# Weighted sums of the sampled values move from GpSimd to VectorE, beside dense attention

## What was changed

Beside dense attention GpSimd keeps `pool_scores` and loses `pool_output`, with the signal that started it. VectorE, after computing the weights `a10`, now runs the branch that it had elsewhere: for each group of four heads a product of 128x1280 elements and a reduction over the ten rows. The products go to a tile of their own, `summed`, so that they share nothing with GpSimd's `prod`. The counts of steps change with it.

```diff
--- before.py
+++ after.py
@@ -480,13 +480,14 @@
     def __init__(self, t, table, qp_dram, idx_dram, wt_dram, out, first, tiles, sums_on_pool=False, into=None):
         HS, SS = self.HS, self.SS
         self.sums_on_pool, self.into = sums_on_pool, into
-        self.pool_steps, self.sums_done, self.a_done = t.sem("pool_steps"), t.sem("sums_done"), t.sem("a_done")
+        self.pool_steps, self.sums_done = t.sem("pool_steps"), t.sem("sums_done")
         self.table, self.drams, self.first, self.tiles = table, (qp_dram, idx_dram, wt_dram, out), first, tiles
         self.rows = [t.sb(f"rows{i}", [P, SS, 2 * PAIR]) for i in range(2)]
         self.idx = [t.sb(f"idx{i}", [P, SS], I32) for i in range(2)]
         self.wt = [t.sb(f"wt{i}", [P, SS, 2]) for i in range(2)]
         self.qp = [t.sb(f"qp{i}", [P, HS * HD]) for i in range(2)]
         self.prod = t.sb("prod", [P, HS // 2, 2 * NK5, HD])
+        self.summed = t.sb("summed", [P, HS // 2, 2 * NK5, HD]) if sums_on_pool else None
         self.s10, self.a10 = t.sb("s10", [P, HS, NK5, 2]), t.sb("a10", [P, HS, NK5, 2])
         self.s5, self.red = t.sb("s5", [P, HS, NK5]), t.sb("sred", [P, HS, 1])
         self.o = None if into else [t.sb(f"so{i}", [P, HS * HD]) for i in range(2)]
@@ -525,8 +526,6 @@
                 self.pool_scores(pool, *before)
             rows_of(j, u, SS // 2, SS)
             if before:
-                if self.sums_on_pool:
-                    self.pool_output(pool, *before)
                 store(*before)
 
         for u in range(2):
@@ -542,7 +541,6 @@
                 half(self.tiles - 1, u, False)
         if self.sums_on_pool:
             self.pool_scores(pool, self.tiles - 1, 1)
-            self.pool_output(pool, self.tiles - 1, 1)
         store(self.tiles - 1, 1)
         for u in range(2):
             if not self.into:
@@ -586,7 +584,7 @@
         HS, prod = self.HS, self.prod
         kv, _ = self.views(u)
         q = self.qp[u][:, :].rearrange("p (h d) -> p h d", h=HS)
-        self.psteps = Steps(pool, self.pool_steps, 22)
+        self.psteps = Steps(pool, self.pool_steps, 12)
         self.psteps.begin(2 * j + u)
         go = lambda ins: (self.psteps.did(ins), self.psteps.settle())
         pool.wait_ge(self.gathered[u], 16 * self.SS * j + 16 * self.SS)
@@ -603,32 +601,13 @@
             go(pool.tensor_tensor(self.s10[:, r, :, :].rearrange("p h k m -> p h (k m)"), prod[:, :, :, 0],
                                   prod[:, :, :, 1], ALU.add))
         pool.sem_inc(self.sums_done, 1)
-
-    def pool_output(self, pool, j, u):
-
-        HS, prod = self.HS, self.prod
-        kv, _ = self.views(u)
-        go = lambda ins: (self.psteps.did(ins), self.psteps.settle())
-        pool.wait_ge(self.a_done, 2 * j + (u + 1))
-        pool.sem_inc(self.passed, 1)
-        for h in (0, HS // 2):
-            r = slice(h, h + HS // 2)
-            go(pool.tensor_tensor(prod[:, :, :, :], kv[:, r, :, 1, :], self.a10[:, r, :, :].rearrange("p h k m -> p h (k m)")
-                                  .unsqueeze(3).to_broadcast([P, HS // 2, 2 * NK5, HD]), ALU.mult))
-            n = NK5
-            go(pool.tensor_tensor(prod[:, :, 0:n, :], prod[:, :, 0:n, :], prod[:, :, n:2 * n, :], ALU.add))
-            go(pool.tensor_tensor(prod[:, :, 0:2, :], prod[:, :, 0:2, :], prod[:, :, 2:4, :], ALU.add))
-            go(pool.tensor_tensor(prod[:, :, 0, :], prod[:, :, 0, :], prod[:, :, 1, :], ALU.add))
-            go(pool.tensor_tensor(self.o[u][:, h * HD:(h + HS // 2) * HD].rearrange("p (h d) -> p h d", h=HS // 2),
-                                  prod[:, :, 0, :], prod[:, :, 4, :], ALU.add))
-        pool.sem_inc(self.o_done[u], 1)
         self.psteps.end()
 
     def scores(self, dve, j, u):
 
         HS, s5, red, s10 = self.HS, self.s5[:, :, :], self.red[:, :, :], self.s10
         kv, w = self.views(u)
-        self.steps = Steps(dve, self.steps_sem, 8 if self.sums_on_pool else 16)
+        self.steps = Steps(dve, self.steps_sem, 12 if self.sums_on_pool else 16)
         self.steps.begin(2 * j + u)
         go = lambda ins: (self.steps.did(ins), self.steps.settle())
         q = self.qp[u][:, :].rearrange("p (h d) -> p h d", h=HS)
@@ -668,19 +647,17 @@
         go(dve.reciprocal(red, red))
         go(dve.tensor_tensor(s5, s5, red.to_broadcast([P, HS, NK5]), ALU.mult))
         go(dve.tensor_tensor(a10, w, s5.unsqueeze(3).to_broadcast([P, HS, NK5, 2]), ALU.mult))
-        if self.sums_on_pool:
-            dve.sem_inc(self.a_done, 1)
-        else:
-            if not self.into:
-                dve.wait_ge(self.o_free[u], j + 1)
-            o = self.into(j, u) if self.into else self.o[u][:, :]
-            for h in (0, HS // 2):
-                r = slice(h, h + HS // 2)
-                go(dve.tensor_tensor(self.prod[:, :, :, :], kv[:, r, :, 1, :], a10[:, r, :, :].rearrange("p h k m -> p h (k m)")
-                                     .unsqueeze(3).to_broadcast([P, HS // 2, 2 * NK5, HD]), ALU.mult))
-                go(dve.tensor_reduce(o[:, h * HD:(h + HS // 2) * HD].rearrange("p (h d) -> p h d", h=HS // 2),
-                                     self.prod[:, :, :, :].rearrange("p h s d -> p h d s"), X, ALU.add))
-            dve.sem_inc(self.o_done[u], 1)
+        if not self.into:
+            dve.wait_ge(self.o_free[u], j + 1)
+        o = self.into(j, u) if self.into else self.o[u][:, :]
+        prod = self.summed if self.sums_on_pool else self.prod
+        for h in (0, HS // 2):
+            r = slice(h, h + HS // 2)
+            go(dve.tensor_tensor(prod[:, :, :, :], kv[:, r, :, 1, :], a10[:, r, :, :].rearrange("p h k m -> p h (k m)")
+                                 .unsqueeze(3).to_broadcast([P, HS // 2, 2 * NK5, HD]), ALU.mult))
+            go(dve.tensor_reduce(o[:, h * HD:(h + HS // 2) * HD].rearrange("p (h d) -> p h d", h=HS // 2),
+                                 prod[:, :, :, :].rearrange("p h s d -> p h d s"), X, ALU.add))
+        dve.sem_inc(self.o_done[u], 1)
         self.steps.end()
```

## The computation

```python
# first layer, attention to the context, and self-attention inside its feed-forward block
x = x + _L0_xattn_ref(_layernorm(x, axis=-1), ctx_1024, ...)
x = x + _L0_ffn_ref(_layernorm(x, axis=-1), ...)
# second layer, sampled attention: B, M, D, H, NK = (4, 1024, 512, 16, 5)
loc_x = jnp.mod(ref + off + loc, sign_lens[:, None, None, None])
xg = loc_x / (key_len - 1) * 2.0 - 1.0
ix = ((xg + 1.0) * key_len - 1.0) / 2.0
x0 = jnp.floor(ix)
dx = ix - x0
i0 = x0.astype(jnp.int32)
i1 = i0 + 1
sk = 0.5 * (w0 * _gather_pad0(Kh, i0) + w1 * _gather_pad0(Kh, i1))
sv = 0.5 * (w0 * _gather_pad0(Vh, i0) + w1 * _gather_pad0(Vh, i1))
scores = jnp.einsum('bhqd,bhqkd->bhqk', Qh / math.sqrt(HD), sk)
attn = jax.nn.softmax(scores, axis=-1)
ctx = jnp.einsum('bhqk,bhqkd->bhqd', attn, sv)
```

## Where the time went without the edit

| | before |
|---|---|
| median of three runs | 4279.17 us (4277.47 to 4282.1) |
| the profiled execution | 4293.47 us, span 4291.8 us |
| mean granted clock | 0.892 |
| TensorE matmul busy | 3554.7 us (83%) |
| VectorE busy | 2219.3 us (52%) |
| ScalarE busy | 1385.0 us (32%) |
| GpSimd busy | 1617.9 us (38%) |

### Its profile

How to read it: one execution, slowest core, us unless ns; L and a number is a source line. 1 busy time by engine, 2 the same in 40 slices (tenths; PEclk the granted TensorE clock), 3 DMA queues, 4 the chain that set the end, 5 groups by cost and what they waited for, 6 DMA issues and landing times. The chain is left out here.

```text
span 4291.8 us, 41358 instructions
## 1 busy us (share of the span) xinstructions
PE 3554.7 (83%) x13568; PEld 1899.8 (44%) x13568; DVE 2219.3 (52%) x3664; ACT 1385.0 (32%) x1710; POOL 1617.9 (38%) x1602
## 2 busy tenths in 40 slices
PE   6997699999798899849999987877977754976976
PEld 5775533333376733323333325665323222433444
DVE  3222566656344455456555534756655654554543
ACT  1010145555312145503444442120442421331332
POOL 1111000000000000007788857664734756777750
PEclk9998789999898999978999997988988866997987
DMA  4444412220232322244333314442534436122110
GB/s 147 146 126 140 130 38 45 45 45 18 77 136 100 106 56 49 50 127 91 84 81 75 74 33 157 147 169 94 122 91 101 109 105 173 54 72 81 55 55 13
DMA packets 385640, 388.25 MB, mean 90 GB/s; under 512 B 241297, under 2 KB 248529, under 8 KB 385121
## 3 DMA queue, kind: packets, MB, share of 16 engines
q1 hardware_dynamic: 316512, 243.73, 20.9%
q0 software_dynamic: 55168, 136.70, 11.2%
q10 hardware_dynamic: 13824, 6.17, 0.6%
HBM read 285.49 MB, written 100.96 MB: 90 GB/s over the span
## 5 line engine op out<-in xcount | busy, mean ns | idle before, releaser
L964 DVE TENSOR_REDUCE cross_mx<-cross_ps_a 128x1 f32<-128x512 f32 x1024 | 659.7, 686 | 421.6 <-PE cross_ps_a L859 417.4
L560 POOL DMA_INDIRECT late_rows<-table,late_idx x640 | 653.8, 1022 | 278.0 <-issue 194.1
L936 ACT ACTIVATE cross_p<-cross_ps_b 128x1024 f32<-128x1024 f32 x512 | 524.4, 1024 | 533.1 <-PE cross_ps_b L883 530.0
L869 PE MATMUL cross_ps_o<-cross_p,cross_v 128*33 128x512 f32 x2048 | 548.3, 614 | 0.3
L1444 POOL IOTA pos_pos_i<- 128x320 int32 x2 | 1.7, 864 | 1313.0 <-POOLq L86 1313.0
L859 PE MATMUL cross_ps_a<-cross_kst,cross_qst 96*128 96x512 f32 x1024 | 372.8, 442 | 91.6 <-DVE cross_oT L1011 54.2
L883 PE MATMUL cross_ps_b<-cross_qst,cross_kst 97*128 97x512 f32 x1024 | 376.4, 449 | 4.8 <-PE cross_ps_o L869 4.8
L505 POOL DMA_INDIRECT cross_rows<-table,cross_idx x320 | 303.3, 948 | 197.6 <-DMA cross_idx<-idx 96.5
L171 PE MATMUL moe_m<-moe_wh,moe_xh 128*128 128x512 f32 x640 | 267.1, 417 | 85.7 <-DVE moe_lo L1325 31.0
L883 PEld LDWEIGHTS cross_ps_b<-cross_qst,cross_kst 97*128 97x128 f32 x1024 | 155.9, 191 | 394.4 <-issue 391.5
L859 PEld LDWEIGHTS cross_ps_a<-cross_kst,cross_qst 96*128 96x128 f32 x1024 | 203.9, 199 | 216.3 <-DVE cross_mx L964 117.2
(11 more groups left out here) (480 smaller groups left out, 5752.3 us busy)
## 6 DMA issues: line engine op xcount, KB each, us to landing
moe_raw<-in_L_ffn_W_experts SPq DMA_DIRECT2D x32, 1024.0 KB, 5.6
table<-ctx_kv POOLq DMA_DIRECT2D x32, 512.0 KB, 8.5
cross_kst<-k_hi SPq DMA_DIRECT2D x64, 256.0 KB, 4.9
moe_raw<-in_L_ffn_W_qkv SPq DMA_DIRECT2D x12, 1024.0 KB, 6.5
late_rows<-table,late_idx POOLq DMA_INDIRECT x640
v<-ctx_vo POOLq DMA_DIRECT2D x8, 1056.0 KB, 8.9
cross_v<-v SPq DMA_DIRECT2D x32, 264.0 KB, 6.4
ctx_x<-in_ctxT SPq DMA_DIRECT2D x8, 1024.0 KB, 5.5
```

What stands on the lines that cost most here:

```text
L560: pool.indirect_dma_start(self.rows[u][:, s, :], None, self.table.rearrange("(n a) -> n a", a=1), bass.IndirectOffsetOnAxis(self.idx[u][:, ...
L869: mm = pe.matmul(ps_o[u % 2][64 * i:64 * i + V1, :], v[u][:, s if KT == 1 else 2 * s + i, :], p[s % PR][:, i * HALF:(i + 1) * HALF], start ...
L936: act.activation(p[s % PR][:, :], ps_b[s % 2][:, :], ACT.Exp, scale=SCALE).then_inc(exp_done[s % 2], 1)
L964: dve.tensor_reduce(mx[:, a, i:i + 1], ps_a[i][:, :], X, ALU.max).then_inc(a_free[i], 1)
```

## Forecast, written ahead of the run

TensorE, in program order, waits for VectorE's row maxima. Cross-attention some 32 us later, less about 3 us of GpSimd's tail, plus 15 us in self-attention, gave +44 us: 4323 us, range 4298 to 4342 us.

## Timing with the edit

New time over old: 1.0122, so slower.

The change made the kernel slower: 4331.11 us (median of four, 4329.09 to 4338.08) against 4280.64 us for the kernel before, a ratio of 1.0122 with a 95% interval from 1.0104 to 1.0139. That is 50.5 us; forecast were 4323 us, or 44 us more than before.

The account below looks back on a forecast made before the run.

Parts of the forecast that it names:

- The main cause: Second cross-attention, mainly: VectorE's added products and sums cost more than the removed waits for GpSimd; whole kernel +44 us.
- The gain that the change brought: Second cross-attention: GpSimd's score sums come in time, so about 42 us lost over seven waiting half tiles go.
- The two rates named for it: Second cross-attention before the change: 281 matmuls in 80 us with a stall, 310 in the window without one.
- The price of the burst: Second cross-attention: VectorE evicts nothing for about 8.9 us, costing 10.6 us in each of seven half tiles, 74 us.
- The net in the cross-attention: Second cross-attention: 74 us lost against 42 us gained, so it ends some 32 us later, less about 3 us.
- GpSimd's tail: End of the second cross-attention: GpSimd's remaining work there shrinks, saving about 3 us.
- The self-attention: First part of the second self-attention: two half tiles each gain a gap with nothing in return, up to 21 us.
- the discount from 21 to 15: First part of the second self-attention: up to 21 us of loss expected, of which the forecast counted 15.
- The way to the other side: TensorE hides half of each burst at full clock: 4 us each, nine cost 36, about 4270 us; faster by over 0.2%: 0.09.

## Review

### Why the prediction was right, point by point

**The main cause.** Forecast were 44 us more, by a burst on VectorE that costs more than the waits it removes; measured were 50.5, and by this path. The change puts 7.7 us of work in one piece on VectorE, the engine whose row maxima TensorE waits for, and it does so for nine half tiles (128 queries, 8 heads) beside maxima. In the trace of the change VectorE took no maximum for 8.87 us; TensorE idled for 6.96 us, its next matmuls ran at the slower clock (a pair of 512 columns in 1.22 us instead of 0.73), and three steps that need 6.3 us took 16.86. Over the seven half tiles in the second cross-attention this cost about 74 us, more than the 43 us that the change gained there. With the weighted sums left out altogether the kernel took 4239.14 us, 92 us less than the change; the two profiled executions are 83.6 us apart, 66.3 in the second cross-attention and 17.1 in the first part of the second self-attention.

The same instructions put at four successive steps of the cross-attention took 4300.91 us, 30.2 below the change, though VectorE was busy for 54.1 us in 80 instead of 50.9. So some 30 of the 74 us are the price of the one piece. The amount of work is not free: in four pieces it still cost that stage about 43 us against undisturbed heads.

**The gain that the change brought.** It was forecast that GpSimd would no longer be late with the score sums, and that this was worth 42 us. The wait did go, from 29.6 to 1.8 us, and its worth was 43.1 us: so much longer than undisturbed were the seven heads of the kernel before in which VectorE waited. (The run without weighted sums shows only 35.8 us for it, since it kept a late half tile of its own, which cost 8.8 us.) That the term is so near is partly luck. The two rates named for it, 281 matmuls in 80 us against 310, are a loss of 7.5 us in 80, which over seven half tiles is more than 50 us, and no row led from there to 42; the real losses ran from 1.9 to 9.1 us for a half tile. The gain is one only if nothing as slow takes its place: with GpSimd's products kept and VectorE's added, the cross-attention took 679.8 us against 676.4 with the change. Once VectorE has the burst, the next half tile's scores come so late that GpSimd, busy as before, is on time. The slower of two loops sets the pace.

**The price of the burst.** Forecast were a gap of 8.9 us and a cost of 10.6 for each of seven half tiles, 74 us; measured were 8.87, 10.5 for the one on the timeline, and 74.1 for the seven heads, of which about 2 are the wait for GpSimd that the change left at the first half tile. The durations of the products (1.49 us) and sums (2.30 to 2.36) were those that the same shapes took on VectorE late in the kernel before. The cost of a gap could be read off the stall of before because it was the same kind of stop for TensorE, clock and all.

**The net in the cross-attention.** Forecast were +32 us, less 3 for GpSimd's tail, so +29; measured +30.5. The two terms held to about 1 us each, and the 3 us of the tail hardly showed: the heads alone differ by 31.0 us.

**The self-attention.** Forecast were up to 21 us for two half tiles, of which 15 were counted, with nothing gained in return, because GpSimd's sums were early there. They were: VectorE waits for none of them in the trace of before. Each burst cost 10.0 us: the two heads with one took 19.99 and 19.94 us from one negated maximum to the next, against 10.0 undisturbed. The stage as a whole grew by 17.1 us, since the smaller stops in it were 2.8 us less than before; these vary, for with the same instructions in this stage two other runs took 198.5 and 195.4 us where the change took 200.9. With this tile alone put back on GpSimd the kernel took 4311.22 us, 19.9 below the change. The kernel came out 6.5 us above the 44 that were forecast: 2 of them are here, where the discount from 21 to 15 rested on no row, 1.5 in the cross-attention, and 3 lie outside the two stages and were not located.

**The way to the other side.** That TensorE would hide half of a burst, for 4270 us, did not come about. TensorE works in program order with two tiles of maxima, and hid under 2 us of 8.87.

The Trainium skill, in "TensorE: Matmul & The Clock Gate", Part 1, gives TensorE two clock states, 1.2 and 2.4 GHz, the lower being the one that it falls to when idle. The trace agrees: after 6.96 us of idle time the matmuls were slower and the granted clock of 80 us was 0.94, while with the work cut into four pieces, where TensorE's longest stops were 1.3 us for a tile of maxima and 2.0 us for the negated maximum, it was 0.98. In the run without weighted sums a stop of 2.85 us was followed by 10 us at a granted clock of 0.50, the lower of the two.

### What to carry to other kernels

When an engine that works in order serves a loop of another engine in small pieces, price extra work by how long it keeps that service away at a stretch, less what the buffers between the two hold, and then look for a place to cut it: here the cut into four was worth 30 us and cost no instruction, and some 43 us of the work's price stayed. A late helper engine is worth unloading only as far as the next slowest loop; a run with the disputed work left out, and one with it done on both engines, tell the two apart. Check first that the run with the work left out is undisturbed, or its own stops are booked as the work's. And a stall that is in the trace already is a good price list for the one that a change will make, if it is about as long: before the change waits of 3.6 to 6.4 us cost 5.1 to 9.1 us, and in the run without weighted sums one of 3.4 us cost 8.8, with the slower clock behind it.

### What the runs showed of the hardware that was not expected

GpSimd's and VectorE's operations can hold each other up when both read two operands from SBUF. With the products on both engines, the trace shows:

```profile
2420.18 1.49 DVE L686 TENSOR_TENSOR cross_summed<-cross_rows,cross_a 128x1280 f32<-128x1280 f32 x1 [0.15 <-DVE cross_a L677]
2420.26 3.61 POOL L622 TENSOR_TENSOR cross_prod<-cross_rows,cross_a 128x1280 f32<-128x1280 f32 x1 [0.50 <-DVEq L679]
2421.70 2.35 DVE L688 TENSOR_REDUCE cross_spare<-cross_summed 128x128 f32<-128x1280 f32 x1
2423.95 1.53 POOL L625 TENSOR_TENSOR cross_prod<-cross_prod 128x640 f32<-128x640 f32 x1
2424.09 2.74 DVE L686 TENSOR_TENSOR cross_summed<-cross_rows,cross_a 128x1280 f32<-128x1280 f32 x1
...
2428.56 2.34 POOL L622 TENSOR_TENSOR cross_prod<-cross_rows,cross_a 128x1280 f32<-128x1280 f32 x1
```

GpSimd's product takes 3.61 us when it starts beside VectorE's, and 2.34 when it doesn't; VectorE's takes 2.74 us beside GpSimd's sum instead of 1.49. VectorE's reduction of one tile, 2.35 us, runs beside GpSimd's product with no loss. The kernel before had such a case in its self-attention, a 128x128 product on VectorE (0.29 us by itself) beside a GpSimd product:

```profile
3126.74 2.93 POOL L597 TENSOR_TENSOR self1a_prod<-self1a_rows,self1a_qp 128x1280 f32<-128x1280 f32 x1
...
3127.38 2.44 DVE L993 TENSOR_TENSOR self1a_o<-self1a_both,self1a_inv 128x128 f32<-128x128 f32 x1
```

It ends at 3129.82, just after GpSimd's product (3129.67). The Trainium skill says in "GPSIMD Engine Reference", section 8, that GpSimd shares its SBUF interfaces with VectorE and that they contend when VectorE has two SBUF inputs; the traces agree, and the times fit the one waiting until the other had nearly finished (durations on GpSimd are rough).
